# Whole normalised rows, filler matmuls and a reordered tail in a six-layer decoder

**Profiler page.** The page is one execution under the profiler, slowest core; times in us unless marked ns, Lnnn a source line. Parts: engine busy times, 40 slices in busy tenths (PEclk is TensorE's granted clock), DMA queues, the critical chain, the costliest instruction groups (busy, mean ns, idle before and its releaser), DMA issues.

```text
span 1543.6 us, 27707 instructions
## 1 busy us (share of the span) xinstructions
PE 1366.4 (89%) x9290; PEld 1103.7 (71%) x9290; DVE 1110.5 (72%) x2430; ACT 929.9 (60%) x2302; POOL 831.1 (54%) x866
## 2 busy tenths in 40 slices
PE   4787999999999999966999999878899998999991
PEld 3566777777777777745899999734556665999891
DVE  4677876766766667646588886389898995867835
ACT  4666565655655556533488884157787873457753
POOL 3655454444444444431588874148796884057740
PEclk9899999999999999975799999988999999999995
DMA  4100000000000000034566657674454331227674
GB/s 150 42 28 7 3 34 1 8 8 1 8 8 2 8 2 1 1 112 171 190 217 229 235 207 235 245 256 134 132 166 130 130 131 55 83 100 242 216 245 173
DMA packets 52942, 167.85 MB, mean 109 GB/s; under 512 B 13178, under 2 KB 22340, under 8 KB 44996
## 3 DMA queue, kind: packets, MB, share of 16 engines
q1 hardware_dynamic: 45316, 145.63, 26.9%
q0 software_dynamic: 7488, 20.46, 4.1%
HBM read 149.28 MB, written 16.78 MB: 108 GB/s over the span
## 4 chain that ended last, share of the span: by engine, by line
PE 32%; DVE 8%; POOL 7%; issue 5%; ACT 3%; DMA 1%; POOLq 0%; DVEq 0%; ACTq 0%; SPq 0%
PE m_ps L1756 9%; PE m_ps L1779 9%; POOL s_hc L2082 4%; PE m_ps L1753 2%; PE m_ps L1774 2%; PE s_yps L2517 2%; DVE s_h L2452 2%; PE m_ps L1736 1%; DVE tokens L1624 1%; DVE m_hs L1552 1%; ACT s_dps L2161 1%; PE m_ps L1704 1%; PE m_ps L1660 1%; DMA table<-m_xn 0%; PE m_ps L1715 0%
## 5 line engine op out<-in xcount | busy, mean ns | idle before, releaser
L306 POOL TENSOR_TENSOR a_pexp<-a_pexp,a_rsum 128x384 f32<-128x384 f32 (+1 forms) x320 | 246.1, 787 | 302.7 <-DVE a_rsum L523 302.7
L396 ACT ACTIVATE a_pexp<-a_ps,a_nmax 128x384 f32<-128x384 f32 (+1 forms) x320 | 180.8, 565 | 171.5 <-DVE a_nmax L519 170.9
L519 DVE TENSOR_REDUCE a_nmax<-a_ps 128x1 f32<-128x384 f32 (+1 forms) x320 | 153.9, 522 | 71.3 <-PE a_ps L620 70.2
L2082 POOL TENSOR_TENSOR s_hc<-s_h,s_bc_rows 128x1024 f32<-128x1024 f32 x64 | 151.0, 2361 | 55.9 <-DVE s_h L2452 55.5
L1756 PE MATMUL m_ps<-m_xT,m_w1s 128*128 128x256 f32 x1032 | 156.9, 290 | 4.4 <-DVE m_xT L1509 4.4
L1779 PE MATMUL m_ps<-m_w2s,m_hs 128*128 128x256 f32 x1032 | 154.1, 286 | 4.5 <-DVE m_hs L1552 3.7
L1103 POOL DMA_INDIRECT m_xrow<-table,m_row_from x78 | 84.4, 1082 | 121.7 <-DVE m_row_from L1451 85.7
L2452 DVE TENSOR_TENSOR_SCAN s_h<-s_dps,s_inp 128x512 f32<-128x512 f32 x128 | 148.8, 1204 | 0.0
L636 PE MATMUL a_ps<-a_ident,a_pexp 128*128 128x128 f32 x896 | 144.3, 274 | 3.4 <-ACT a_pT L255 3.0
L1756 PEld LDWEIGHTS m_ps<-m_xT,m_w1s 128*128 128x128 f32 x1032 | 138.6, 195 | 5.1 <-DVE m_xT L1509 4.8
L1779 PEld LDWEIGHTS m_ps<-m_w2s,m_hs 128*128 128x128 f32 x1032 | 136.6, 192 | 6.4 <-ACT m_yrow L1238 3.4
(11 more groups left out here) (442 smaller groups left out, 3572.9 us busy)
## 6 DMA issues: line engine op xcount, KB each, us to landing
s_bc_rows<-s_bc_table SPq DMA_DIRECT2D x64, 512.0 KB, 3.7
arrived<-in_down SPq DMA_DIRECT2D x29, 1024.0 KB, 6.2
arrived<-in_up SPq DMA_DIRECT2D x23, 1024.0 KB
m_w<-in_up SPq DMA_DIRECT2D x16, 512.0 KB
m_w<-in_down SPq DMA_DIRECT2D x16, 512.0 KB
carried_up<-in_up SPq DMA_DIRECT2D x8, 512.0 KB, 5.8
carried_down<-in_down SPq DMA_DIRECT2D x8, 512.0 KB, 7.8
arrived<-results SPq DMA_DIRECT2D x3, 1024.0 KB, 8.5
```

The source lines that it names most:

```text
L306: nc.gpsimd.tensor_tensor(pexp[:, r, 0:n], pexp[:, r, 0:n], rsum[:, r:r + 1].to_broadcast([128, n]), ALU.mult).then_inc(normed, 1)
L396: nc.scalar.activation(pexp[:, r, 0:n], ps_s[score_bank(u)][:, 0:n], ACT.Exp, bias=nmax[:, r:r + 1], accum_out=sums[:, r:r + 1]).then_inc( ...
L519: nc.vector.tensor_reduce(nmax[:, u % RING:u % RING + 1], ps_s[score_bank(u)][:, 0:keys_of(u)], AX.X, ALU.max, negate=True).then_inc(maxed, 1)
L2082: nc.gpsimd.tensor_tensor(halves(hc[:, u % HC_RING, :]), halves(h[:, u % H_RING, :]), bc_rows[:, u % BC_RING, 1, :].unsqueeze(1).to_broadc ...
```

**Starting point.**

| what | value |
|---|---|
| median time | 1532.83 us |
| profiled execution, its own time | 1545.79 us |
| its span in the profile | 1543.6 us |
| TensorE busy, share of the span | 1366.4 us, 89% |
| VectorE busy | 1110.5 us, 72% |
| ScalarE busy | 929.9 us, 60% |
| GpSimd busy | 831.1 us, 54% |
| mean granted TensorE clock | 0.947 |

**Computes.**

```python
# layer 0, expert layer (8 experts, F = 1024, top 2)
xn = (x - mu) * jax.lax.rsqrt(var + LN_EPS) * gamma + beta
probs = jax.nn.softmax(xn @ Wr + br, axis=-1)
scores, idx = jax.lax.top_k(probs, K)
full = relu(xn @ W1_e + b1_e) @ W2_e + b2_e               # for the chosen experts
c = jnp.einsum('ef,efh->eh', jax.nn.relu(b1), W2) + b2    # the "constant" of each expert
output = jnp.sum(scores[..., None] * (sel_full - c[idx] + c.sum(axis=0)), axis=2)

# layer 1, state space, 16 states; then linear attention; then 8 experts + a shared one
h = A_bar * h + (d_t * x_t)[:, :, None] * B_t[:, None, :]
y_t = jnp.einsum('bdn,bn->bd', h, C_t)
y = jnp.swapaxes(ys, 0, 1) + D * x                        # D * x is the skip term
probs = jax.nn.softmax(xt @ Wg, axis=-1)                  # router of the last layer
```

**Change tried.** In the first expert layer the normalised rows of all 16 tiles get a place of their own, which the one-hot matrix low_hot takes over later; the wait of VectorE for the store moves from the third group to the place in front of low_hot. TensorE gets 34 matmuls of 256 columns whose result is not used: 4 in front of the transposes, 12 in front of the counts, 6 and 8 in front of the slot numbers' product, 4 behind the constants. In the state space layer the skip term's products stand in front of the wait for the chunk's last unit. The last chunk but one's router jobs all go behind Z; the gap between Y and X gets 6 filler matmuls. Two of GpSimd's weight splits come later (59 and 61 in place of 54 and 58), and H comes at the 8th unit of a chunk instead of the 5th. TensorE and GpSimd of the last layer wait for H's logits.

```diff
         if ln_rows is not None:
-            xn_ring = sb("xn", [128, 2 * GROUP, D])
-            xn_of = lambda t: xn_ring[:, t % (2 * GROUP), :]
-            xn_group = lambda g: xn_ring[:, g % 2 * GROUP:(g % 2 + 1) * GROUP, :]
+            with nc.sbuf_tensor(f"{name}_xn", [128, TT, D], fp32) as xn:
+                pass
+            assert PAIRS * 128 == TT * D
+            xn_of = lambda t: xn[:, t, :]
+            xn_group = lambda g: xn[:, g * GROUP:(g + 1) * GROUP, :]
         low_hot = sb("low_hot", [128, PAIRS, 128], fp32r)
...
         def _(pool):
             rows_ready(pool)
+            if shared:
+                pool.wait_ge(*carried["logits_in"])
...
                     norm_stats(slice(g * GROUP, (g + 1) * GROUP))
-                    if g >= 2:
-                        dve.wait_ge(s_stored[g - 2], 16)
-                        dve.wait_ge(s_tr, (g - 1) * GROUP)
...
                 numbers_by_high_digit()
+                for g in range(GROUPS):
+                    dve.wait_ge(s_stored[g], 16)
+                dve.wait_ge(s_tr, TT)
                 for c in range(4):
                     low_digits(c)
...
+            def occupy(count):
+
+                for n in range(count):
+                    nc.tensor.matmul(ps[5][:, 0:D], ident[:], bcast[:, 1, :], start=True, stop=True)
+
+            if not shared:
+                pe.wait_ge(s_rows[1], 16)
+                occupy(4)
             for t in range(TT if not shared else 0):
...
             if not shared:
                 constant(0)
+                occupy(12)
                 count_slots()
-                for e in range(1, 5):
+                for e in range(1, 4):
                     constant(e)
+                occupy(6)
+                constant(4)
+                occupy(8)
                 numbers_of_slots()
                 for e in range(5, E):
                     constant(e)
+                occupy(4)
                 pe.wait_ge(s_from, 1)
...
                 last_columns(0)
                 last_columns(1)
+                pe.wait_ge(*carried["logits_in"])
                 transposes(0)
...
-        ROUTER_JOBS = {15: ("G0", 1), 0: ("G1", 2), 4: ("H", 2)}
-        LOADS_AT, IDENT_AT, HIGH_AT, LOW_AT = 28, 35, (52, 53, 54, 55), (53, 54, 55, 58)
+        ROUTER_JOBS = {15: ("G0", 1), 0: ("G1", 2), 7: ("H", 2)}
+        LOADS_AT, IDENT_AT, HIGH_AT, LOW_AT = 28, 35, (52, 53, 54, 55), (53, 55, 59, 61)
...
-            return [... if u // N >= behind] if u % N in ROUTER_JOBS else []
+            return [... if 0 <= u // N - behind < LAST - 1] if u % N in ROUTER_JOBS else []
...
             def accumulate(u):
...
+                if n == N - 1:
+                    for k in range(KD):
+                        nc.tensor.matmul(y_ps[:, k * W:(k + 1) * W], diag[:, k, :], xT[:, k, cols(c)], start=False, stop=False)
                 pe.wait_ge(weighted, u + 1)
                 for k in range(KD):
-                    last = nc.tensor.matmul(y_ps[...], ident[:], hc[...], start=(n == 0), stop=False)
+                    last = nc.tensor.matmul(y_ps[...], ident[:], hc[...], start=(n == 0), stop=(n == N - 1))
                 last.then_inc(pe_summed, 1)
-                if n == N - 1:
-                    for k in range(KD):
-                        last = nc.tensor.matmul(y_ps[:, k * W:(k + 1) * W], diag[:, k, :], xT[:, k, cols(c)], start=False, stop=True)
-                    last.then_inc(y_total, 1)
...
             for job in BEHIND_JOBS.values():
                 behind(CH - 1, job)
                 if job == "Y1":
-                    router("G1", LAST - 1)
-                    router("H", LAST - 1)
-                    occupy(2)
-            occupy(9)
+                    occupy(6)
+            router("G0", LAST - 1)
+            router("G1", LAST - 1)
+            occupy(1)
+            router("H", LAST - 1)
+            occupy(1)
```

More of the change, by code:

```diff
@@ L1907, in state_space_and_linear_layers @@
         STATS_AT, ROOT_AT, NORM_AT = {"y": 4, "z": 12}, {"y": 4, "z": 12}, {"y": 7, "z": 14}
-        ROUTER_JOBS = {15: ("G0", 1), 0: ("G1", 2), 4: ("H", 2)}
-        LOADS_AT, IDENT_AT, HIGH_AT, LOW_AT = 28, 35, (52, 53, 54, 55), (53, 54, 55, 58)
+        ROUTER_JOBS = {15: ("G0", 1), 0: ("G1", 2), 7: ("H", 2)}
+        LOADS_AT, IDENT_AT, HIGH_AT, LOW_AT = 28, 35, (52, 53, 54, 55), (53, 55, 59, 61)
         E, FT = carried["wr"].shape[2], carried["down"].shape[1]
         def router_jobs_at(u):
-            return [(job, u // N - behind) for job, behind in [ROUTER_JOBS[u % N]] if u // N >= behind] if u % N in ROUTER_JOBS else []
+            return [(job, u // N - behind) for job, behind in [ROUTER_JOBS[u % N]] if 0 <= u // N - behind < LAST - 1] if u % N in ROUTER_JOBS else []
         def chunk_of(c, up, down):
@@ L1939, in state_space_and_linear_layers @@
             JOBS += jobs_at(u // N, u % N) + [f"{job}.{b}" for job, b in linear_jobs_at(u)] + [f"{job}.{c}" for job, c in router_jobs_at(u)]
-        JOBS += [f"Y0.{LAST}", f"Y1.{LAST}", f"G1.{LAST - 1}", f"H.{LAST - 1}"] + [f"{j}.{LAST}" for j in BEHIND_JOBS.values() if j[0] != "Y"]
+        JOBS += [f"{j}.{LAST}" for j in BEHIND_JOBS.values()] + [f"{j}.{LAST - 1}" for j in ("G0", "G1", "H")]
         NUMBER = {j: i for i, j in enumerate(JOBS)}
@@ L1954, in state_space_and_linear_layers @@
         inp_ready = sem("inp_ready"); decayed = sem("decayed"); scanned = sem("scanned")
-        weighted = sem("weighted"); pe_summed = sem("pe_summed"); y_total = sem("y_total"); y_copied = sem("y_copied")
+        weighted = sem("weighted"); pe_summed = sem("pe_summed"); y_copied = sem("y_copied")
         l_w = sem("l_w"); cx_in = [sem("cx_in0"), sem("cx_in1")]; k_maxed = sem("k_maxed"); k_exped = sem("k_exped"); k_recip = sem("k_recip"); k_soft = sem("k_soft"); masked = sem("masked")
@@ L2191, in total @@
             def total(c):
-                act.wait_ge(y_total, c + 1)
+                act.wait_ge(pe_summed, N * (c + 1))
                 nc.scalar.copy(ysum[:, c % 2, :], y_ps[:]).then_inc(y_copied, 1)
@@ L2303, in _ @@
                     softmax(sequence_at(u, 5))
-            act.wait_ge(y_total, CH)
+            act.wait_ge(pe_summed, N * CH)
             for half in range(2):
@@ L2309, in _ @@
                 behind(LAST, job)
-                if job == "Y1":
-                    router("G1", LAST - 1)
-                    router("H", LAST - 1)
+            for job in ("G0", "G1", "H"):
+                router(job, LAST - 1)
         @block.vector
@@ L2514, in accumulate @@
                     pe.wait_ge(y_copied, c)
+                if n == N - 1:
+                    for k in range(KD):
+                        nc.tensor.matmul(y_ps[:, k * W:(k + 1) * W], diag[:, k, :], xT[:, k, cols(c)], start=False, stop=False)
                 pe.wait_ge(weighted, u + 1)
                 for k in range(KD):
-                    last = nc.tensor.matmul(y_ps[:, k * W:(k + 1) * W], ident[:], hc[:, u % HC_RING, k * W:(k + 1) * W], start=(n == 0), stop=False)
+                    last = nc.tensor.matmul(y_ps[:, k * W:(k + 1) * W], ident[:], hc[:, u % HC_RING, k * W:(k + 1) * W], start=(n == 0), stop=(n == N - 1))
                 last.then_inc(pe_summed, 1)
-                if n == N - 1:
-                    for k in range(KD):
-                        last = nc.tensor.matmul(y_ps[:, k * W:(k + 1) * W], diag[:, k, :], xT[:, k, cols(c)], start=False, stop=True)
-                    last.then_inc(y_total, 1)
             def rows_back(c, half):
```

**After the run.** Run time stayed within half a per cent, down by 0.46%.

The changed kernel took 1525.27 us (median of 9 executions, 1522.41 to 1529.08) against 1532.12 us before (9 executions, 1530.98 to 1536.01). The ratio is 0.9954, with a 95% interval of 0.9942 to 0.9966, which is 7.0 us less (5.2 to 8.9). The change is faster by over 0.2%, inside the range and 0.8 us above the predicted time.

A forecast was written before the change was run, and what follows sets the result against it. The prediction took one chain of waits in the first expert layer, from normalised rows to first tile, to set the time; 7 us in front and 1 us in the tail gave 1532.8 - 8 = 1524.8, stated as 1524.5 us, range 1518.5 to 1530.

The forecast's parts named there:

- The wait for the store: First expert layer, VectorE's 7.17 us wait before the third group: removed, about 3 us gained as TensorE becomes the limit.
- The four fillers in front: Before the first expert layer's transposes: they start TensorE's row of tiles some 1.5 us later.
- priced at 5 us more: Router's stretch, first expert layer: if the fillers raised the clock, the store's wait would give 8 us, not 3.
- The slot numbers' product at full clock: First expert layer: 6.99 us at half clock, a like one 3.50; 2.8 of the 3.5 us counted as gain.
- The first products of tile 0 at full clock: First expert layer: 5.49 us becomes 2.9, gaining 2.6 us if the fillers' effect lasts over the gather.
- The delay by twelve fillers: Gap of 7.2 us in the first expert layer: fillers start at half clock, 1.5 us of delay charged.
- The case in which the clock stays at half through both gaps: First expert layer: 26 fillers take 26 us instead of 13, pushing counts and slot numbers back; 1542 us, slower 0.05.
- The front, 7 us in all: First expert layer's sum: 3 + 2.8 + 2.6 - 1.5 = 7 us, passed on since TensorE is busy behind.
- The tail, 1 us: End of the state space layer: 1.2 us and 0.5 us gained, about 0.6 us lost, together 1 us.
- X, the columns behind the first norm: Tail: TensorE no longer held by router's logits and two fillers once the first normalised half is ready, 1.2 us.
- the late H: In front of the last layer: the late G1 and H cost about 0.6 us.
- G0's 0.5 us: Full TensorE queue in the tail: with router job G0 gone from it, 0.5 us gained.

The follow-up runs named there:

- the whole front: Kernel before with the whole change of the first expert layer (rows and 34 fillers) and none of the tail's: 1529.25 us, ratio 0.9971.
- the rows alone: Kernel before with the normalised rows all on chip, no fillers and no change of the tail: 1529.64 us, ratio 0.9980.
- the state space part alone: Kernel before with only the change of the state space layer, its tail and the waits of the last layer: 1531.34 us, ratio 0.9993.

**Why the prediction was right.**

The direction, the range and the size held: 8 us less were forecast, 7.0 came. The main cause is the one named first: the normalised rows no longer wait for the store of the first group to free a place. With that alone the kernel took 1529.64 us, 3.1 us less than before by the ratio to executions beside it, of 4.4 us that the whole front gives. But it is less than half of the 7.0, and the size of the rest is luck: the front was forecast at 7 us and gave 4.4, and a gain of 2.6 us and a loss of about as much, neither of them counted, lie in the state space layer and behind it.

- The wait for the store, 3 us of 7.17. The prediction took all 7.17 us as time in which VectorE waits, and said that TensorE, at half clock, becomes the limit and lets through only part. Measured with the rows alone: 3.1 us, and the router's last product 27.4 us after the layer's start in place of 30.4 to 30.6. TensorE did become the limit: the clock stayed at 0.50 there with TensorE busy all 12 of 12 us. But 7.17 us is how long the store took; VectorE stood idle for 3.60 us of it, TensorE for 2.36 us, and from its first transpose to the last router product TensorE's row of tiles got 2.7 us shorter. The four fillers in front, which were to cost 1.5 us, move the first transpose, but with or without them the last router product comes at 27.4 to 27.5 us. Nor did it help where they raised the clock, which was priced at 5 us more: in the changed kernel's trace it stood at 1.00 from 686.60 to 690.00, then fell back to 0.50.
- The slot numbers' product at full clock, 2.8 us. This is the step that failed, the term that was counted as if it reached tile 0. The product took 5.1 us in place of 7.0, 1.9 us less, and the gather of tile 0's rows was asked for 1.7 us earlier than with the rows alone. None of it arrived: behind the product the constants waited 0.29 and 0.53 us for weights that come behind tile 0's own in the transfers, ran at half clock, and four fillers of 2.96 us followed. Tile 0's transposes came 0.7 us later with all fillers than with none. With two of the constants' loads asked for earlier (in the kernel with the further tail) those waits were gone and the last constant ended 1.2 us earlier.
- The first products of tile 0 at full clock, 2.6 us. Measured 3.13 us in place of 5.49, 2.4 us less. Right, but the four fillers that hold the clock for it are also what delays it: without them the next mark came 1.2 us earlier.
- The delay by twelve fillers, 1.5 us. The counts started 8.0 us behind the last router product in place of 7.2, so 0.7 us later. The clock rose among the twelve: they took 6.25 us, where the four in front, at half clock, took 3.55 us, which would be 10.7 for twelve. The case in which the clock stays at half through both gaps did not occur.
- The front, 7 us in all. With the whole front and none of the rest the kernel took 1529.25 us, 4.4 us less (2.6 to 6.3 by the interval of the ratio).
- The tail, 1 us. With the state space part alone the kernel took 1531.34 us, 1.1 us less, with an interval that includes none. It is made of other things than forecast.
  - The place of H, the router's logits, in a chunk was not counted at all, and is worth 2.6 us (with that one number changed alone the kernel took 1531.00 us, ratio 0.9983, interval 0.9969 to 0.9996). In the fifth unit its 1.85 us stand in TensorE's queue in front of the product D1, which VectorE has to copy out before its next scan. In every trace with H there, 107.6 to 107.7 us passed from unit 36 to the last; in every trace with H in the eighth unit, 104.9 to 105.1.
  - X, the columns behind the first norm, started 5.12 us behind the last sum in place of 6.17, so 1.05 us earlier (forecast 1.2), and with the late H 9.57 us passed from X to the last layer in place of 9.12, so 0.45 us went back (forecast 0.6).
  - G0's 0.5 us came in part: the last sum ended 7.5 us behind the last scan with the old tail, and 6.9 to 7.1 in four traces of the changed one. In the changed kernel's own trace it ended after 8.3 us, because the clock, which falls to half at the 3.07 us wait in front of the last sums, stayed there for 6.8 us and not for 3.4.
  - The nine fillers that used to stand in front of the last layer are gone, and two are left beside H. In six traces of kernels with the changed tail the last layer took 225.7 to 229.9 us, 228.5 on the mean; in seven with nine fillers there it took 224.2 to 227.1, 225.9 on the mean (the first trace of before, 238.4 us at clock 1.00 there, is left out of the mean). That loss of some 2.6 us was missed. It does not fall on every execution: in four of the six the last layer began at half clock and took 228.3 to 229.9 us, while in the changed kernel's own trace and one more it began at full clock and took 225.7 and 227.3 us. None of those with nine fillers began at half clock.

So the change gains in three places, the store's wait (3.1 us), the clock in front of and in tile 0 (1.3 us) and H's place (2.6 us), some 7 us together; a tail shorter by about 1 us stands against an entry of the last layer that costs 2.6 us on the mean. That leaves 5.4 us, inside the measured 5.2 to 8.9 us, though not at its middle. A further tail, in which nine fillers stand in front of the last layer again and the router's jobs are back in their old places, speaks for the missing fillers as the cause of that loss: its three traces all begin the layer at full clock, and the layer took 225.6, 227.0 and 227.1 us. But since the jobs moved as well, the fillers by themselves are not singled out, and its time, 1525.74 us, is not shown to be shorter. That this entry is what spreads the changed kernel's times from 1522.4 to 1529.1 us is only argued.

The Trainium skill ("TensorE: Matmul & The Clock Gate", section "Why this matters for your kernels") advises against idle gaps of TensorE between bursts of matmuls. The trace agrees at the last sums: the wait there was 3.07 us, the clock half behind it, and with the wait filled 1.00 throughout. At the entry of the last layer that advice does not explain the fall: in the trace of the changed kernel with its weight splits put back, where the layer began at half clock, TensorE had stood idle for no more than 0.65 us at a time in the 10 us before.

**What to carry to other kernels.**

Read the idle time of the engine that waits, not the length of the transfer it waits for: a store of 7.17 us held VectorE for 3.60 us. Before counting a gain on one engine, read what else the next step waits for: a product that ended 1.7 us earlier gave nothing, because transfers and fillers stood behind it in the same queue. Small off-path jobs are not free where they stand in front of a product that the limiting engine waits for; list, for each slot of the schedule, what comes next in that queue. And whoever takes fillers away because useful work replaces them should read the granted clock of the stage behind: here the next layer began at half clock in four of six traces without them.

**What was not expected of the hardware.**

- The half-clock stretch behind one and the same wait of TensorE (3.07 us) lasted differently in traces of the same code: the first sum behind it took 3.62 us for 4 records in one trace of the kernel before and 2.70 us in the other (below), where full clock gives 1.88 to 1.98. The Trainium skill ("TensorE: Matmul & The Clock Gate", section "What's actually happening") says that the number of slow matmuls differs from run to run of one kernel; the traces agree.

```profile
1280.66 2.70 PE L2517 MATMUL s_yps<-s_hc,s_ident 128*128 128x512 f32 x4 [3.07 <-POOL s_hc L2082]
```

- TensorE's clock stayed at 0.50 through 12 us in which it was busy all the time with transposes and router products, and rose within twelve fillers that took 6.25 us.
- The same four fillers in front of the router raised the clock behind them in six of the nine traces that have them, and not in the other three; the last router product came at the same mark, 27.4 to 27.6 us, in eight of the nine.
- The two traces of the kernel before differ by 2.2 us in the 64 units of the state space layer, and not at all from unit 36 on (107.6 us in both); the traces of kernels with H in its new place agree there within 0.2 us (104.9 to 105.1). What differs up to that unit stays open.
